# Doubly stochastic scaling in the FFN tail: half steps as a scan over quotients of sums, written out straight

### Which function is being tuned?

```python
def sinkhorn_log(logits, num_iters=50, tau=0.1):
    Z = logits / tau
    u0 = jnp.zeros(Z.shape[:-1], Z.dtype)
    v0 = jnp.zeros_like(u0)
    def step(carry, _):
        u, v = carry
        u = -jax.nn.logsumexp(Z + v[..., None, :], axis=-1)
        v = -jax.nn.logsumexp(Z + u[..., :, None], axis=-2)
        return ((u, v), None)
    (u, v), _ = jax.lax.scan(step, (u0, v0), None, length=num_iters)
    return jnp.exp(Z + u[..., :, None] + v[..., None, :])
...
H_res = sinkhorn_log(H_res_logits)
H_pre = jax.nn.softmax(H_pre_logits, axis=-1)
H_post = jax.nn.softmax(H_post_logits, axis=-1)
g = jax.nn.sigmoid(gate)[0]
H_res = (1.0 - g) * I + g * H_res
x_pre = jnp.einsum('btnc,btn->btc', x_streams, H_pre)
y = x_pre @ W_branch
x_mixed = jnp.einsum('btij,btjc->btic', H_res, x_streams)
y_distributed = jnp.einsum('btc,btn->btnc', y, H_post)
return (x_mixed + y_distributed).reshape(B, T, nC)
```

### What was edited?

The quotients between neighbouring sums take the place of separate factors. One `tensor_tensor_scan` (state = state * a + b along the free dimension) over 4 groups of 8 elements forms all four weighted sums of a half step, up to a common scale. A copy of three sums and a reciprocal of three sums fill the multipliers of the next scan. `kk` is also written by ScalarE into two zero-padded layouts, one for rows and one for columns; these and the multipliers are cleared at the start of the kernel. The loop is gone and after the first scan the other 97 stand one after the other. The last normalisation is a reciprocal, a weighing, a sum, a reciprocal and a multiplication. The flag is now taken from the shifted logits with a limit of 57 in place of 64.

```diff
-SINK_UNROLL = 7
-SPREAD_MAX = 64.0
+SPREAD_MAX = 57.0
+SUM_SCALE = 2.0 ** -41
...
+        kz = [sb("kz_row", [TOK, NS, 8]), sb("kz_col", [TOK, NS, 8])]
+        sq = sb("sq", [TOK, NS, 8])
+        sx = sb("sx", [TOK, NS, 8])
...
+            act.wait_ge(sk_cleared, 4)
+            for r, order in ((1, "j i"), (0, "i j")):
+                nc.scalar.activation(kz[r][:, :, 0:7:2], sh[:, 0:16].rearrange(f"p (i j) -> p {order}", j=NS), ACT.Exp,
+                                     scale=INV_TAU).then_inc(kz_ready, 1)
...
+            for x in (*kz, sq):
+                nc.vector.memset(x[:, :, :].rearrange("p i j -> p (i j)"), 0.0).then_inc(sk_cleared, 1)
+            dve.wait_ge(sk_cleared, 3)
+            nc.vector.memset(sq[:, :, 7], SUM_SCALE).then_inc(sk_cleared, 1)
...
-            step(nc.vector.tensor_reduce(zlim[:, 0:1], lg[:, 0:16], AX_X, ALU.max), wait=False)
-            step(nc.vector.tensor_reduce(zlim[:, 1:2], lg[:, 0:16], AX_X, ALU.min))
-            step(nc.vector.tensor_tensor(zlim[:, 2:3], zlim[:, 0:1], zlim[:, 1:2], ALU.subtract), DVE_SPREAD, wait=False)
+            dve.wait_ge(dve_step, DVE_SHIFT)
+            step(nc.vector.tensor_reduce(zlim[:, 0:1], sh[:, 0:16], AX_X, ALU.min), DVE_SPREAD, wait=False)
...
+            def flat(x):
+                return x[:, :, :].rearrange("p i j -> p (i j)")
+            def sink_scan(r):
+                nc.vector.tensor_tensor_scan(flat(sx), flat(sq), flat(kz[r]), 0.0, ALU.mult, ALU.add).then_inc(sk_linear, 1)
+            def sink_quotients():
+                def to_rows(n):
+                    return sx[:, n:n + NS - 1, 7].unsqueeze(1).to_broadcast([TOK, NS, NS - 1])
+                nc.vector.tensor_copy(sq[:, :, 2:7:2], to_rows(1)).then_inc(sk_linear, 1)
+                nc.vector.reciprocal(sq[:, :, 1:7:2], to_rows(0)).then_inc(sk_linear, 1)
...
-            def sink_invert(r):
-                nc.vector.reciprocal(HALVES[r][2][:, :], sums[:, :]).then_inc(sk_linear, 1)
 
             dve.wait_ge(act_step, ACT_K)
-            sink_sum(kk)
+            nc.vector.tensor_reduce(sx[:, :, 7], rows_of(kk, "i j"), AX_X, ALU.add).then_inc(sk_linear, 1)
             dve.wait_ge(act_step, ACT_HP)
             step(nc.vector.tensor_reduce(hsum[:, 0:2], fours(hp[:, :]), AX_X, ALU.add), wait=False)
             dve.wait_ge(sk_linear, 1)
-            sink_invert(0)
+            sink_quotients()
             dve.wait_ge(dve_step, DVE_HP - 2)
             step(nc.vector.reciprocal(hsum[:, 2:4], hsum[:, 0:2]), wait=False)
-            dve.wait_ge(sk_linear, 2)
-            sink_weigh(1)
+            dve.wait_ge(kz_ready, 1)
+            dve.wait_ge(sk_linear, 3)
+            sink_scan(1)
             dve.wait_ge(dve_step, DVE_HP - 1)
             step(nc.vector.tensor_tensor(fours(hp[:, :]), fours(hp[:, :]), hsum[:, 2:4].unsqueeze(2).to_broadcast([TOK, 2, 4]),
                                          ALU.mult), DVE_HP, wait=False)
-            dve.wait_ge(sk_linear, 3)
+            dve.wait_ge(sk_linear, 4)
+            sink_quotients()
+            dve.wait_ge(pe_step, PE_WIDE)
+            step(nc.vector.tensor_reduce(wide[:, 0:1], p_kv[3][0:1, 0:TOK], AX_X, ALU.min))
+            step(nc.vector.tensor_scalar(wide_flag[:, :], wide[:, 0:1], -SPREAD_MAX / INV_TAU, None, ALU.is_lt), DVE_FLAG)
+            again = dve.value_load(wide_flag[0:1, 0:1])
+            dve.wait_ge(kz_ready, 2)
+            for n in range(2, 2 * SINK - 1):
+                dve.wait_ge(sk_linear, 3 * n)
+                sink_scan(n % 2)
+                dve.wait_ge(sk_linear, 3 * n + 1)
+                if n < 2 * SINK - 2:
+                    sink_quotients()
+            done = 6 * SINK - 5
+            nc.vector.reciprocal(uu[:, :], sx[:, :, 7]).then_inc(sk_linear, 1)
+            dve.wait_ge(sk_linear, done + 1)
+            sink_weigh(1)
+            dve.wait_ge(sk_linear, done + 2)
             sink_sum(tt)
-            dve.wait_ge(sk_linear, 4)
-            sink_invert(1)
-            dve.wait_ge(pe_step, PE_WIDE)
-            step(nc.vector.tensor_reduce(wide[:, 0:1], p_kv[3][0:1, 0:TOK], AX_X, ALU.max))
-            step(nc.vector.tensor_scalar(wide_flag[:, :], wide[:, 0:1], SPREAD_MAX / INV_TAU, None, ALU.is_gt), DVE_FLAG)
-            again = dve.value_load(wide_flag[0:1, 0:1])
-            with dve.Fori(0, (SINK - 1) // SINK_UNROLL) as turn:
-                for k in range(SINK_UNROLL):
-                    for r in range(2):
-                        done = 6 * (SINK_UNROLL * turn + k) + 3 * r + 5
-                        dve.wait_ge(sk_linear, done)
-                        sink_weigh(r)
-                        dve.wait_ge(sk_linear, done + 1)
-                        sink_sum(tt)
-                        dve.wait_ge(sk_linear, done + 2)
-                        sink_invert(r)
-            dve.wait_ge(sk_linear, 6 * SINK - 1)
-            nc.vector.tensor_tensor(rows_of(tt, "i j"), rows_of(kk, "i j"), inner(vv), ALU.mult).then_inc(sk_linear, 1)
-            dve.wait_ge(sk_linear, 6 * SINK)
-            nc.vector.tensor_tensor(rows_of(hres, "i j"), rows_of(tt, "i j"), outer(uu), ALU.mult).then_inc(sk_linear, 1)
-            dve.wait_ge(sk_linear, 6 * SINK + 1)
+            dve.wait_ge(sk_linear, done + 3)
+            nc.vector.reciprocal(vv[:, :], sums[:, :]).then_inc(sk_linear, 1)
+            dve.wait_ge(sk_linear, done + 4)
+            nc.vector.tensor_tensor(rows_of(hres, "j i"), rows_of(tt, "i j"), outer(vv), ALU.mult).then_inc(sk_linear, 1)
+            dve.wait_ge(sk_linear, done + 5)
```

More of the change, by code:

```diff
@@ L39 @@
 INV_TAU = 10.0
-SINK_UNROLL = 7
-assert (SINK - 1) % SINK_UNROLL == 0
-SPREAD_MAX = 64.0
+SPREAD_MAX = 57.0
+SUM_SCALE = 2.0 ** -41
 SPREAD_FLOOR = 80.0
@@ L287, in perceiver @@
         sk_linear = sem("sk_linear")
+        sk_cleared = sem("sk_cleared")
+        kz_ready = sem("kz_ready")
         inv_spread = sem("inv_spread")
@@ L305, in perceiver @@
         DVE_SHIFT = DVE_LG + 3
-        DVE_SPREAD = DVE_SHIFT + 3
+        DVE_SPREAD = DVE_SHIFT + 1
         DVE_HP = DVE_SPREAD + 3
@@ L688, in _ @@
             pe.wait_ge(dve_step, DVE_SPREAD)
-            nc.tensor.transpose(p_kv[3][0:1, 0:TOK], zlim[:, 2:3], ident[0:TOK, 0:TOK]).then_inc(pe_step, 1)
+            nc.tensor.transpose(p_kv[3][0:1, 0:TOK], zlim[:, 0:1], ident[0:TOK, 0:TOK]).then_inc(pe_step, 1)
             pe.wait_ge(pool_step, POOL_XPRE)
```

### Where does the old version spend its time?

One profiled execution on the slowest core, in us unless ns is written; L12 is line 12 of the kernel. 1 busy time (PEld: TensorE's weight loads), 2 busy tenths in 40 slices (PEclk: granted clock), 3 DMA queues, 4 the chain that ended last, 5 costly groups with the idle time before them and its releaser, 6 DMA issues.

```text
span 1040.4 us, 17289 instructions
## 1 busy us (share of the span) xinstructions
PE 938.9 (90%) x6152; PEld 874.2 (84%) x6152; DVE 738.2 (71%) x1449; ACT 598.1 (57%) x971; POOL 325.0 (31%) x268
## 2 busy tenths in 40 slices
PE   5999999999999999999999999999999999998000
PEld 4999998999999999999989999899999999765000
DVE  6476668776777777678787668877677777522777
ACT  3465757667767658666676766766676666510000
POOL 3463543322333331333322233323233333000201
PEclk9999999999999999999999999999999999999555
DMA  9658474443455334464444436345345556450000
GB/s 285 130 119 171 99 165 70 109 92 55 98 90 94 84 71 89 93 112 72 73 98 86 91 73 107 68 98 102 57 86 93 122 136 149 112 179 1 0 0 5
DMA packets 256787, 99.74 MB, mean 96 GB/s; under 512 B 210432, under 2 KB 248192, under 8 KB 256704
## 3 DMA queue, kind: packets, MB, share of 16 engines
q1 hardware_dynamic: 256704, 98.66, 45.2%
HBM read 47.11 MB, written 0.13 MB: 45 GB/s over the span
## 4 chain that ended last, share of the span: by engine, by line
PE 77%; DVE 10%; ACT 4%; POOL 4%; issue 3%; DMA 1%; SPq 1%; DVEq 0%; ACTq 0%; POOLq 0%
PE p_kv L454 15%; PE p_kv L456 15%; PE p_kv L455 15%; PE p_s L454 4%; PE p_o L454 4%; PE p_o L456 4%; PE p_o L455 4%; PE p_s L456 4%; PE p_s L455 4%; PE p_kv L644 3%; POOL kt_lo L881 2%; PE p_f L498 2%; DVE tt L1260 2%; DVE sums L1264 2%; PE p_kv L584 1%
## 5 line engine op out<-in xcount | busy, mean ns | idle before, releaser
L876 POOL TENSOR_TENSOR rc<-rc,rs 128x448 f32<-128x448 f32 x112 | 131.7, 1175 | 382.5 <-DVE rs L1027 382.4
L455 PE MATMUL p_kv<-wv_lo,ct_hi 128*128 128x256 f32 x784 | 222.0, 283 | 0.0
L454 PE MATMUL p_kv<-wv_hi,ct_hi 128*128 128x256 f32 x784 | 221.9, 283 | 0.0
L456 PE MATMUL p_kv<-wv_hi,ct_lo 128*128 128x256 f32 x784 | 221.8, 283 | 0.0
L881 POOL TENSOR_TENSOR kt_lo<-rc,kt_hi 128x448 fp32r<-128x448 f32 x112 | 152.6, 1363 | 152.1 <-ACT kt_hi L708 152.1
L1043 DVE SCALAR_TENSOR_TENSOR planes<-scores,planes 128x896 f16<-128x896 f32 x112 | 124.6, 1113 | 88.9 <-ACT planes L734 88.0
L454 PE MATMUL p_kv<-ct_hi,wk_hi 128*128 128x448 f32 x448 | 166.0, 371 | 7.9 <-DVE ct_lo L996 7.9
L456 PE MATMUL p_kv<-ct_hi,wk_lo 128*128 128x448 f32 x448 | 164.5, 367 | 0.0
L455 PE MATMUL p_kv<-ct_lo,wk_hi 128*128 128x448 f32 x448 | 164.4, 367 | 0.0
L455 PEld LDWEIGHTS p_kv<-wv_lo,ct_hi 128*128 128x128 f32 x784 | 150.5, 192 | 0.4
L454 PEld LDWEIGHTS p_kv<-wv_hi,ct_hi 128*128 128x128 f32 x784 | 150.4, 192 | 0.5
(11 more groups left out here) (142 smaller groups left out, 1741.2 us busy)
## 6 DMA issues: line engine op xcount, KB each, us to landing
ctx_raw<-in_ctxT SPq DMA_DIRECT2D x49, 256.0 KB, 3.7
stage<-in_wq SPq DMA_DIRECT2D x16, 512.0 KB, 6.5
turned<-planes SPq DMA_TRANSPOSE x224, 3.0
cos_sb<-in_cosT SPq DMA_DIRECT2D x7, 448.0 KB, 3.7
sin_sb<-in_sinT SPq DMA_DIRECT2D x7, 448.0 KB, 4.6
mask_sb<-in_mask SPq DMA_DIRECT2D x14, 224.0 KB, 3.7
wo_ct<-in_wo SPq DMA_DIRECT2D x1, 2304.0 KB, 13.8
stage<-in_wk SPq DMA_DIRECT2D x4, 512.0 KB, 3.7
```

The costliest lines, as they stand in the source:

```text
L454: nc.tensor.matmul(out, w_hi, x_hi, start=start, stop=False)
L455: nc.tensor.matmul(out, w_hi, x_lo, start=False, stop=False)
L456: return nc.tensor.matmul(out, w_lo, x_hi, start=False, stop=stop)
L876: nc.gpsimd.tensor_tensor(rc[:, i % 2, 0:HB], rc[:, i % 2, 0:HB], rs[:, i % 2, 0:HB], ALU.add).then_inc(k_rotated, 1)
```

### What were the times without the change?

| What | Value |
|---|---|
| Median of 3 runs | 1042.12 us (1041.84 to 1042.85) |
| Profiled execution, time / span | 1042.17 us / 1040.4 us |
| VectorE busy, 0 to 964.33 us | 678.75 us, 1127 instructions |
| VectorE busy, 964.33 to 966.85 us | 1.59 us, 14 instructions |
| VectorE busy, 966.85 to 973.27 us (GpSimd is busy too) | 5.74 us, 16 instructions |
| VectorE busy, 973.27 to 1031.83 us (rest of the scaling) | 46.75 us, 282 instructions |
| VectorE busy, 1031.83 to 1040.40 us (output) | 5.39 us, 13 instructions |

### What did the forecast say?

VectorE's latency-bound chain after the attention was taken to set the end: 98 x 0.60 + 6 x 0.36 + 0.40 = 61.4 us before, 96 x 0.53 + 0.25 + 1.0 = 52.1 us after; 9.3 us less, 1032.8 us, range 1028 to 1039 us.

### Did it help?

About level: a run takes 0.28% less time than it did.

The changed kernel takes 1039.27 us (median of 16 runs, 1038.19 to 1043.38) against 1042.74 us of the kernel before (16 runs); the ratio is 0.9972, interval 0.9964 to 0.9980. It is 3.5 us faster by the medians, where 9.3 us had been forecast. All runs count in the ratio, also one of the kernel before and three of the changed one that lie some 4 us above the rest, so it is a little nearer to 1 than the quotient of the medians, 0.9967.

The account below looks back on a forecast made before the run.

Parts of the forecast that it names:

- The direction: Whole kernel: faster with chance 0.93, within 0.2% with 0.03, slower with 0.04.
- the place: All of the change acts in VectorE's chain after the attention, from 964 us to 1032 us.
- the reciprocal was costed by its fixed latency: Each half step's reciprocal: an operation costs its fixed latency, not its elements; 0.20 us of the half step.
- the forecast value: Steady half step after the change: 0.25 + 0.08 + 0.20 = 0.53 us, against 0.60 us before.
- the delays behind GpSimd should stay: Two-input operations beside GpSimd: delays, as 1.04 us for one normally taking 0.17 us, stay, as the scan has two inputs.
- VectorE's chain set the end: From 964 us to 1032 us VectorE alone sets the end, each operation waiting for the one before.
- Two independent small operations: Copy and reciprocal of a half step: start 0.08 us apart, not 0.20 us, removing about 0.12 us.
- The scan over 32 elements: First operation of each half step: 0.22 us at two steps an element, 0.19 us at one.
- Six turn ends: Ends of loop turns before the change: 0.36 us more each, entered as 6 x 0.36 us.
- The closing operations: End of the scaling: 0.25 us for the last scan and 1.0 us for five operations, against 0.40 us before.
- The straight-line instructions: Half steps without the loop: arrive in time; if late, a half step is 0.66 us and the kernel about 1046 us.
- The clears at the start: Start of the kernel: the added clears fall into a wait for the input.

### Why was the prediction wrong in size?

The forecast was 9.3 us less from the scaling; the trace shows 2.85 us less there, and the medians of the kernels lie 3.5 us apart. (The scaling is the stretch of VectorE from the last shift of the logits to the first use of the result; a half step is one normalisation of rows or columns, three small VectorE operations.) The direction, the place and most terms held. Two terms did not, and they took away nearly all that the scan was to bring.

**Main cause of the outcome: what the kernel gained is the written-out loop, and the scan itself brings next to nothing.** The kernel before with only its loop written out takes 1039.30 us, ratio 0.9968 (0.9956 to 0.9980), and the changed one 1039.27 us, ratio 0.9972 (0.9964 to 0.9980). These intervals leave room for a difference of about 1 us; in the traces the scaling takes 65.00 us in the one and 64.65 us in the other, against 67.50 us before. Against the written-out kernel, a steady half step with the scan is 0.583 instead of 0.602 us, 1.7 us less over 90 half steps, and the closing is 0.3 us shorter (1.51 us from the last scan on, against two half steps of 0.602 and 0.64 us). That is given back beside GpSimd: after 8.9 us the changed kernel has come to its fifth half step, the written-out one to its eighth, and three half steps of 0.583 us are 1.75 us.

**The step that failed first: the reciprocal was costed by its fixed latency.** The prediction held that an operation of this chain costs its latency and not its elements, and gave the reciprocal 0.20 us from start to next start, the interval of a reciprocal over 4 elements, though the change gives it 12. It takes 0.216 us and with the gap 0.25 us. That is 0.05 us in each of 96 half steps, 5 us of the 6.4 us that the forecast missed by. It is the reciprocal and its width: with a copy in its place, same operands and same overlap (which scales nothing any more), the operation took 0.160 us and the half step 0.528 us, the forecast value; and in the kernel before a reciprocal over 16 elements in place of 4 grew from 0.170 to 0.245 us and made the scaling 6.75 us longer. The rows to see it by were in the profile before: 0.170 us for 4 elements, 0.253 us for 16 (on 128 partitions). Interpolated to 12 elements that is 0.170 + 8 x 0.0069 = 0.225 us. The prediction took the cost of an element only from a two-input operation, 1.0 ns. The Trainium skill (VectorE: DVE Perf Modes, section "First, the fixed hardware budget") says that the reciprocal is an iterative division with a repeat count of 8. The traces agree in kind, since its elements cost several times those of other operations. An estimate from that count, eight times 1.0 ns, would be 8 ns for each element; the traces show 5.8 to 6.9 ns.

**The step that failed second: "the delays behind GpSimd should stay".** Before, one of three operations of a half step, the two-input weighing, waited whenever a GpSimd operation ran. After, two of three do: the scan, and the copy, which took up to 1.25 us in place of 0.17 us. In the kernel before the seventh half step started 8.94 us after the shift, with the change the fifth 8.89 us after it: 2 x 0.583 - 0.05 = 1.1 us lost. With the copy written as a sum over an axis of one element, none of these lasted over 0.16 us beside GpSimd, the eighth half step started 9.14 us after the shift, and the kernel took 1037.66 us, 1.6 us less than the changed one. The Trainium skill (SBUF — State Buffer, section "Who interferes with whom") says that VectorE and GpSimd take a shared pair of ports under an exclusive lock, that a copy can take it as well as a two-input operation, and that `tensor_reduce` never contends on trn2. This case's traces agree: 1.25 us for the copy, 0.16 us for the reduction at the same place.

**The steps that held.** VectorE's chain set the end: no other engine's work stands in it after GpSimd stops. Two independent small operations start 0.083 to 0.09 us apart, forecast 0.08 us. The scan over 32 elements takes 0.216 us, forecast 0.22 us at two steps an element, where one step would have given 0.19 us; two steps is also what the Trainium skill's half throughput (DVE: opcode table, instruction layouts, handler registers and perf-mode slots, section on datapath and trigger behaviour) would make it, though no run here varied the scan's width. Six turn ends were to give 2.2 us, 0.36 us each by the first of them; the written-out loop shows 0.32 us for each on average, 1.9 us. That it gained 2.5 us in the scaling is partly luck: 0.6 us came from one half step more beside GpSimd, which the prediction did not foresee. The closing operations were to cost 0.85 us more than before, and cost 1.51 - 0.63 = 0.88 us more. The straight-line instructions arrived in time: half steps of 0.602 us and 0.583 us without a gap. The clears at the start fell into the wait for the input, which fell from 0.56 us to under 0.1 us.

The sum with the two terms put right: -9.3 + 96 x 0.053 + 1.1 = -3.1 us, against -2.85 us in the trace. The difference of the medians is some 0.6 us larger than that. Of this, 0.40 us is the output behind the scaling, which the forecast left out: it takes 8.54 and 8.57 us in the two kernels with the loop and 8.13 to 8.19 us in the four without it, as the store of the result lands 2.6 us after its issue in the former and 2.3 us in the latter. So it goes with the loop too; why is not shown. The last 0.2 us no run here assigns.

### What carries over to other kernels?

In a chain of tiny operations the fixed latency is most of the cost but not for every operation: before one is widened, look in the profile for the same operation at two widths and take the slope from there. Overlapping two independent operations saves about 0.12 us, and a slope of 6 ns over 8 more elements takes 0.05 us of it back. Where GpSimd works beside such a chain, count how many operations of each round wait for it; a copy between SBUF tiles is one of them, and the same move written as a reduction over an axis of one is not. Try the plain part of a combined change alone: here, writing out the loop gave the whole gain. Read a repeated event at more than one place: the one turn's end that the forecast used was the longest of the six (0.96 us, the others 0.92 us).

### What did the runs show of the hardware that was not expected?

- A reciprocal on VectorE costs 5.8 to 6.9 ns per element beyond 4 (0.170 us for 4, 0.216 us for 12, 0.245 and 0.253 us for 16 elements on 64 and 128 partitions); a copy or a reduction of 12 elements takes 0.160 to 0.167 us.
- A copy of 12 elements between SBUF tiles ended together with the GpSimd operation that ran beside it, after up to 1.25 us; a `tensor_reduce` and a reciprocal at the same place kept their 0.16 and 0.21 us.
- A turn's end of VectorE's hardware loop costs 0.32 us over a half step written out straight, and 0.24 us where the loop's reciprocals were widened from 4 to 16 elements. Written out, the 92 half steps (276 operations) behind GpSimd's work ran without gaps, with two transfers of instructions among them.
- The store of the result landed 2.6 us after its issue in the two kernels with the loop, where one transfer of instructions ran beside it, and 2.3 us after it in the four without, where none did.
